# New instruction lists for all engines of an adaLN transformer block, with fewer idle transposes on TensorE

### Which function is being tuned?

```python
# x (32, 256, 128), c (32, 128), 16 heads of 8, feed-forward width 352
mod = (silu(c) @ wmod).reshape(32, 6, 1, 128)
sa, ca, ga, sb, cb, gb = (mod[:, i] for i in range(6))
ga, gb = sign(ga) * max(|ga|, 0.25), sign(gb) * max(|gb|, 0.25)
h = layernorm(x) * (1 + ca) + sa
q, k, v = h @ Wq + bq, h @ Wk + bk, h @ Wv + bv      # each viewed as (b, head, 8, 256)
attn = softmax(einsum('bhdt,bhds->bhts', k, v) * temperature)
x = x + ga * einsum('bhdt,bhts->bhds', q, attn).reshape(b, 256, 128)
h = layernorm(x) * (1 + cb) + sb
# fp4_linear: both operands rounded to FP4 with one scale per 16 neighbours
x = x + gb * fp4_linear(silu(fp4_linear(h, w_gate)) * fp4_linear(h, w_up), w_down)
```

### Which lines change?

The operations stay, with few exceptions of who does them; their order in all five lists is new, and so are the PSUM banks. The calls of `keep_warm` go from 45 with 128 transposes to 5 with 48: 34 ahead of the first data, 8 after the first scores of batch 1 and 6 after the first scores of batch 3. In the tail, ScalarE and TensorE have the same operations in new order, and some quantising steps move between VectorE and GpSimd. The loads are asked for in another order. ScalarE takes over half of the zeroing of `select`, and copies Q of batch 1.

```diff
 # loads on SyncE
-            load_x(0); load_x(1); load_x(3); load_x(2); load_ff(0); load_bias(); load_ff(2); load_w_qkv()
-            load_ff(1); load_gates_w(); sp.wait_ge(v_hi_done, 2); store_split(1, 1, 0); sp.wait_ge(k_hi_done, 2)
+            load_x(0); load_x(1); load_bias(); load_ff(1); load_gates_w(); load_w_qkv(); load_x(3); load_ff(0)
+            load_ff(2); load_x(2); sp.wait_ge(v_hi_done, 2); store_split(1, 1, 0); sp.wait_ge(k_hi_done, 2)
 # GpSimd, the end of its list
-            rstd2_pow(2)._wait_ge(variance2_done, 3); hid_scale(1, 0)._wait_ge(hid_max_done, 3); q_scaled_part(3, 2)
-            pool.wait_ge(hid_transpose_done, 1); hid_y(1, 0)._wait_ge(hid_recip_done, 3)
...
-            hid_sub(1, 1)._wait_ge(dve_hid_add_done, 2); h2_scale(3)._wait_ge(h2_max_done, 4)
-            hid_rescale(1, 1)._wait_ge(pool_hid_sub_done, 3); hid_rescale(1, 0); h2_y(3)._wait_ge(h2_recip_done, 4)
-            hid_sub(2, 0)._wait_ge(dve_hid_add_done, 4); hid_rescale(2, 1)._wait_ge(dve_hid_sub_done, 2)
-            hid_rescale(2, 0)._wait_ge(pool_hid_sub_done, 4); hid_rescale(3, 1)._wait_ge(dve_hid_sub_done, 4)
+            hid_y(1, 0)._wait_ge(hid_recip_done, 3); hid_scale(1, 1)._wait_ge(hid_max_done, 4)
+            h2_add(2)._wait_ge(h2_magic_done, 3); hid_y(1, 1)._wait_ge(hid_recip_done, 4)
+            h2_rescale(2)._wait_ge(dve_h2_sub_done, 1); hid_add(1, 0)._wait_ge(hid_magic_done, 3)
+            rstd2_pow(3)._wait_ge(variance2_done, 4); hid_rescale(1, 0)._wait_ge(dve_hid_sub_done, 1); hid_add(1, 1)
+            h2_scale(3)._wait_ge(h2_max_done, 4); hid_sub(1, 1)._wait_ge(pool_hid_add_done, 4)
+            hid_rescale(1, 1)._wait_ge(pool_hid_sub_done, 3); pool.wait_ge(hid_max_done, 5)
+            hid_scale(2, 1)._wait_ge(pool_hid_rescale_done, 4); hid_rescale(2, 0)._wait_ge(dve_hid_sub_done, 2)
+            hid_add(2, 1); hid_sub(2, 1)._wait_ge(pool_hid_add_done, 5)
+            hid_rescale(2, 1)._wait_ge(pool_hid_sub_done, 4)
 # TensorE, the beginning of its list
-            keep_warm(16, 3)._wait_ge(make_ident_done, 1); keep_warm(8, 2)
-            x_transpose(0)._wait_ge(dve_normalise1_done, 1); pe.wait_ge(w_mod_loaded, 16)
-            condition()._wait_ge(condition_silu_done, 1); keep_warm(8, 3); keep_warm(2, 3)
+            keep_warm(10, 5)._wait_ge(make_ident_done, 1); keep_warm(8, 1); keep_warm(16, 4)
+            pe.wait_ge(w_mod_loaded, 16); condition()._wait_ge(condition_silu_done, 1)
+            x_transpose(0)._wait_ge(pool_normalise1_done, 1); gates_ps()._wait_ge(w_gates_loaded, 16)
...
-            scores(0, 8); scores(0, 14)._wait_ge(exps_done, 9); keep_warm(10, 6)
...
-            keep_warm(2, 6); scores(0, 12)._wait_ge(exps_done, 13); q_proj(3); scores(1, 1)._wait_ge(exps_done, 14)
...
-            scores(1, 0)._wait_ge(exps_done, 16); keep_warm(2, 6); pe.wait_ge(k_loaded[1][1], 16)
...
+            keep_warm(8, 5)._wait_ge(dve_ff_out_done, 1); pe.wait_ge(k_loaded[1][1], 16)
...
+            scores(3, 3)._wait_ge(exps_done, 45); keep_warm(6, 6)._wait_ge(silu_done, 1)
 # TensorE, the end of its list
-            down_proj(0, 1); keep_warm(2, 0); keep_warm(2, 0); h2_transpose(2)._wait_ge(pool_h2_rescale_done, 3)
-            gate_proj(2, 0)._wait_ge(act_h2T_out_done, 2); gate_proj(2, 1); up_proj(2, 0); up_proj(2, 1)
-            keep_warm(2, 4); keep_warm(2, 4); hid_transpose(1, 1)._wait_ge(pool_hid_rescale_done, 3)
...
-            down_proj(2, 0)._wait_ge(hidT_out_done, 6); keep_warm(2, 3); keep_warm(2, 1); keep_warm(2, 3)
-            keep_warm(2, 3); keep_warm(2, 3); keep_warm(2, 6); hid_transpose(3, 0)._wait_ge(dve_hid_rescale_done, 1)
+            gate_proj(3, 0)._wait_ge(act_h2T_out_done, 3); gate_proj(3, 1); up_proj(3, 0); up_proj(3, 1)
+            hid_transpose(2, 0)._wait_ge(pool_hid_rescale_done, 5); pe.wait_ge(silu_done, 8)
+            down_proj(2, 0)._wait_ge(hidT_out_done, 5); pe.wait_ge(times_up_done, 8)
+            hid_transpose(2, 1)._wait_ge(pool_hid_rescale_done, 6); down_proj(2, 1)._wait_ge(hidT_out_done, 6)
+            hid_transpose(3, 0)._wait_ge(dve_hid_rescale_done, 1)
+            hid_transpose(3, 1)._wait_ge(dve_hid_rescale_done, 2); down_proj(3, 0)._wait_ge(hidT_out_done, 7)
             down_proj(3, 1)._wait_ge(hidT_out_done, 8)
```

More of the change, by code:

```diff
@@ L43 @@
 MAGIC = 2.0 ** 22
[L47 to L54, removed]
+XT_BANK, KV_BANK = (5, 6, 4, 5), (5, 4, 5, 6)
+Q_BANK, MIX_BANK = (6, 6, 4, 7), (5, 6, 7, 6)
+H2T_BANK = (7, 7, 7, 7)
+DOWN_BANK = ((7, 7), (5, 5), (7, 7), (0, 4))
+GATE_BANK = ((6, 6), (5, 4), (5, 7), (1, 7))
+UP_BANK = ((4, 4), (7, 5), (4, 6), (2, 0))
+HIDT_BANK = ((3, 6), (2, 6), (6, 0), (1, 6))
+COND_BANK, GATES_BANK, FFW_BANK = 7, 4, (5, 4, 5)
 def adaln_block(nc, x, w_qkv, b_rows, columns, w_ffn, wmod, out):
@@ L147, in adaln_block @@
[L147 to L152, removed]
@@ L153, in adaln_block @@
-        dve_q_out_done, dve_residual1_done, exps_done, ff_add_done = (
-            sem(n) for n in ("dve_q_out_done", "dve_residual1_done", "exps_done", "ff_add_done"))
+        act_h2T_out_done, act_h_out_done, act_q_out_done, act_zero_select_done = (
+            sem(n) for n in ("act_h2T_out_done", "act_h_out_done", "act_q_out_done", "act_zero_select_done"))
+        biases_hi_done, condition_done, condition_silu_done, condition_tanh_done = (
+            sem(n) for n in ("biases_hi_done", "condition_done", "condition_silu_done", "condition_tanh_done"))
@@ new lines, in adaln_block @@
+        down_proj_done, dve_ff_out_done, dve_ff_scale_done, dve_h2_add_done = (
+            sem(n) for n in ("down_proj_done", "dve_ff_out_done", "dve_ff_scale_done", "dve_h2_add_done"))
+        dve_h2_rescale_done, dve_h2_scale_done, dve_h2_sub_done, dve_h_out_done = (
+            sem(n) for n in ("dve_h2_rescale_done", "dve_h2_scale_done", "dve_h2_sub_done", "dve_h_out_done"))
+        dve_hid_add_done, dve_hid_rescale_done, dve_hid_scale_done, dve_hid_sub_done = (
+            sem(n) for n in ("dve_hid_add_done", "dve_hid_rescale_done", "dve_hid_scale_done", "dve_hid_sub_done"))
@@ L155, in adaln_block @@
+        dve_hid_y_done, dve_normalise1_done, dve_q_out_done, dve_q_scaled_done = (
+            sem(n) for n in ("dve_hid_y_done", "dve_normalise1_done", "dve_q_out_done", "dve_q_scaled_done"))
+        dve_q_scaled_part_done, dve_residual1_done, exps_done, ff_add_done = (
+            sem(n) for n in ("dve_q_scaled_part_done", "dve_residual1_done", "exps_done", "ff_add_done"))
         ff_exponent_done, ff_magic_done, ff_max_done, ff_recip_done = (
@@ L158, in adaln_block @@
             sem(n) for n in ("ff_rescale_done", "ff_sub_done", "ff_transpose_done", "ff_y_done"))
-        first_stacks_done, gate1_done, gate_proj_done, gates_floor_done = (
-            sem(n) for n in ("first_stacks_done", "gate1_done", "gate_proj_done", "gates_floor_done"))
+        first_stacks_done, gate1_done, gate_proj_done, gates_done = (
+            sem(n) for n in ("first_stacks_done", "gate1_done", "gate_proj_done", "gates_done"))
         gates_ps_done, gates_signed_done, h2_exponent_done, h2_magic_done = (
@@ L181, in adaln_block @@
[L181 to L192, removed]
+        pool_hid_y_done, pool_normalise1_done, pool_q_scaled_done, pool_q_scaled_part_done = (
+            sem(n) for n in ("pool_hid_y_done", "pool_normalise1_done", "pool_q_scaled_done", "pool_q_scaled_part_done"))
@@ new lines, in adaln_block @@
+        pool_residual1_done, pool_zero_k_done, pool_zero_select_done, q_proj_done = (
+            sem(n) for n in ("pool_residual1_done", "pool_zero_k_done", "pool_zero_select_done", "q_proj_done"))
+        residual2_done, row_sums_inv_done, row_sums_inv_part_done, rstd1_pow_done = (
+            sem(n) for n in ("residual2_done", "row_sums_inv_done", "row_sums_inv_part_done", "rstd1_pow_done"))
+        rstd2_pow_done, scale2_done, scaled_norm2_done, scores_done = (
+            sem(n) for n in ("rstd2_pow_done", "scale2_done", "scaled_norm2_done", "scores_done"))
@@ new lines, in adaln_block @@
+        shift2_done, shift_and_scale_done, shifted_norm2_done, silu_done = (
+            sem(n) for n in ("shift2_done", "shift_and_scale_done", "shifted_norm2_done", "silu_done"))
+        stack_out_done, stats1_rows_done, stats2_rows_done, tanh_done = (
+            sem(n) for n in ("stack_out_done", "stats1_rows_done", "stats2_rows_done", "tanh_done"))
+        times_up_done, up_proj_done, v_hi_done, v_lo_done = (
+            sem(n) for n in ("times_up_done", "up_proj_done", "v_hi_done", "v_lo_done"))
@@ L193, in adaln_block @@
+        variance1_done, variance2_done, x_transpose_done, zero_bias_done = (
+            sem(n) for n in ("variance1_done", "variance2_done", "x_transpose_done", "zero_bias_done"))
         ident_zeroed, wd_T_copied = (
@@ L431, in shift2, with h2_y, h2_sub, hid_scale @@
                 return nc.gpsimd.tensor_tensor(halves(h2[:, :]), h2_c[:, :, :], both(mod_bc[:, b, 1, :]), ALU.add).then_inc(shift2_done, 1)
+            def h2_y(b):
```

(119 more changed lines are left out.)

649 lines of the change are left out of this document (268 added, 381 removed).

### Where does the old version spend its time?

The page is one execution under the profiler, slowest core; times in us unless marked ns, Lnnn a source line. Parts: engine busy times, 40 slices in busy tenths (PEclk is TensorE's granted clock), DMA queues, the critical chain, the costliest instruction groups (busy, mean ns, idle before and its releaser), DMA issues.

```text
span 114.8 us, 2231 instructions; the slowest of 8 cores (112.2 to 114.8 us)
## 1 busy us (share of the span) xinstructions
PE 101.5 (88%) x699; PEld 70.6 (61%) x699; DVE 98.6 (86%) x265; ACT 79.8 (70%) x295; POOL 59.1 (52%) x95
## 2 busy tenths in 40 slices
PE   3969996999999999986999897999998895999790
PEld 3958574767787944564446474455554764858670
DVE  0889999868469879697999999999999999999940
ACT  3939686968497997999999999999990131333030
POOL 6894994950880200156141368997966647062110
PEclk9999997555555569999999999999999999999998
DMA  2993093459300189992955000000000001000021
GB/s 48 189 241 111 3 312 86 158 147 275 125 1 0 49 49 158 294 318 61 254 134 164 0 0 0 0 0 9 0 0 0 6 0 46 0 0 0 0 91 49
DMA packets 9479, 9.70 MB, mean 84 GB/s; under 512 B 886, under 2 KB 8824, under 8 KB 9468
## 3 DMA queue, kind: packets, MB, share of 16 engines
q1 hardware_dynamic: 9180, 9.43, 31.3%
q10 hardware_dynamic: 288, 0.13, 0.5%
HBM read 5.89 MB, written 3.68 MB: 83 GB/s over the span
## 4 chain that ended last, share of the span: by engine, by line
DVE 48%; PE 27%; ACT 11%; DMA 5%; issue 3%; SPq 2%
DVE neg_max L764 12%; ACT probs L576 5%; ACT probs L578 5%; PE banks L1147 5%; DMA b_raw<-b_rows 4%; PE banks L1121 4%; PE banks L1125 3%; PE banks L1086 3%; PE banks L1096 3%; DVE hid L865 3%; DVE hid_am L870 2%; DVE hid_q L894 2%; DVE hid_q L247 2%; DVE silu_g L851 2%; PE banks L1067 2%
## 5 line engine op out<-in xcount | busy, mean ns | idle before, releaser
L764 DVE TENSOR_REDUCE neg_max<-banks 128x2 f32<-128x512 f32 x64 | 41.7, 677 | 5.3 <-PE banks L1122 3.9
L576 ACT ACTIVATE probs<-banks,neg_max 128x256 f32<-128x256 f32 x64 | 33.6, 525 | 5.3 <-DVE neg_max L764 5.2
L578 ACT ACTIVATE probs<-banks,neg_max 128x256 f32<-128x256 f32 x64 | 33.7, 527 | 0.0
L1125 PE MATMUL banks<-v_stack,k_stack 128*128 128x256 f32 x48 | 18.5, 390 | 3.0 <-ACT probs L578 2.8
L1147 PE MATMUL banks<-probs,q_z 128*32 128x256 f32 x256 | 18.8, 402 | 0.4 <-POOL q_z L485 0.3
L1125 PEld LDWEIGHTS banks<-v_stack,k_stack 128*128 128x128 f32 x48 | 9.7, 202 | 14.1 <-ACT probs L578 12.1
L1067 PE MATMUL banks<-ident 128*128 128x128 f32 x83 | 17.9, 316 | 0.0
L578 ACT ACTIVATION_READ_ACCUMULATOR probs<-banks,neg_max 128x1 f32 x64 | 16.7, 262 | 0.0
L576 ACT ACTIVATION_READ_ACCUMULATOR probs<-banks,neg_max 128x1 f32 x64 | 16.4, 256 | 0.0
L1126 PE MATMUL banks<-v_stack,k_stack 128*128 128x256 f32 x48 | 13.9, 295 | 0.0
L1065 PE MATMUL banks<-ident 128*128 128x128 f32 x45 | 12.0, 290 | 1.8 <-POOL ident L342 1.8
(11 more groups left out here) (150 smaller groups left out, 220.0 us busy)
## 6 DMA issues: line engine op xcount, KB each, us to landing
split_dram<-kv_hi SPq DMA_DIRECT2D x6, 256.0 KB, 3.0
split_dram<-kv_lo SPq DMA_DIRECT2D x6, 256.0 KB, 3.6
v_stack<-split_dram SPq DMA_DIRECT2D x3, 512.0 KB, 4.4
k_stack<-split_dram SPq DMA_DIRECT2D x12, 128.0 KB, 3.7
mod_bc<-mod_dram SPq DMA_DIRECT2D x4, 256.0 KB, 7.5
x_in<-x SPq DMA_DIRECT2D x4, 128.0 KB, 3.6
w_ff<-w_ffn SPq DMA_DIRECT2D x2, 192.0 KB, 4.7
out<-out_t SPq DMA_DIRECT2D x3, 128.0 KB, 1.8
```

Source lines behind the costliest of these rows:

```text
L576: first = nc.scalar.activation(probs[p][:, h, 0, :], scores_of(j)[:, 0, :], ACT.Exp, bias=neg_max[:, p, n:n + 1], accum_out=row_sum[:, p, ...
L578: nc.scalar.activation(probs[p][:, h, 1, :], scores_of(j)[:, 1, :], ACT.Exp, bias=neg_max[:, p, n + 1:n + 2], accum_out=row_sum[:, p, h, 1 ...
L764: return nc.vector.tensor_reduce(neg_max[:, b % 2, 2 * j:2 * j + 2], scores_of(j), AX.X, ALU.max, negate=True).then_inc(max_one_done, 1)
L1125: first = nc.tensor.matmul(to[:, 0, :], k_stack[p][:, h, 0:128], v_stack[p][:, g, :], start=True, stop=True)
```

### How long did it take before?

| | |
|---|---|
| time, median of 2 runs | 116.26 us (116.26 to 116.27) |
| profiled execution, its own time | 116.52 us |
| its span on the slowest core (core 7) | 114.8 us |
| spans of the 8 cores | 112.2 to 114.8 us |
| mean granted TensorE clock of the cores | 0.893 (core 7) to 0.966 (core 3) |
| busy on core 7: TensorE, VectorE, ScalarE, GpSimd | 101.5, 98.6, 79.8, 59.1 us |

### What was expected?

TensorE at the lower clock was taken to bound about 18 to 42 us, VectorE about 85 us to the end. The sum was 116.3 - 2.9 saved + 1.7 for the clock = 115.1 us, range 112.0 to 118.4.

### What happened to the run time?

Change in run time: +4.5%.

The change made the kernel slower: 122.22 us median (120.97 to 125.53) against 116.55 us (115.64 to 117.58) for the kernel before in the same rounds, a ratio of 1.045 (95% interval 1.037 to 1.053). The forecast was 115.1 us with 112.0 to 118.4. In some executions the cores of one die run longer at a lower clock (in the profiled one of the changed kernel by 1.2%); the medians hold these too, while the ratios leave them out, so two medians don't divide to their ratio.

What follows compares the result with a forecast made beforehand.

Steps and rivals of the forecast that it cites:

- the idle transposes between the scores stand in the way: Slow front stretch: ten idle transposes on the chain cost 2.3 us, two pairs 0.9; eight remain, 1.8; about 1.4 us saved.
- the clock may fall in the tail: Tail without its 54 idle transposes: projections and other TensorE work may take twice as long, about half hidden; 1.7 us weighed.
- moving quantising steps from VectorE to GpSimd saves 1.0 us: Tail: three 352-column additions and one multiplication leave VectorE, a rescale and small parts come back; about 1.0 us net saved.
- an earlier request for biases and weights gives 0.5 us: Start of the kernel: biases and gate weights are asked for earlier, put at 0.5 us saved.
- The strongest rival: Tail at lower clock from its beginning, last two batches exposed, twice 2.8 us, front saving lost: 119 us; over 2% slower 0.23.

### Why was the prediction wrong?

- **That the idle transposes between the scores stand in the way, and that taking them out saves about 1.4 us.** This step failed, with its sign. The chain did run over a group of ten of them for 2.3 us, in a stretch where TensorE is at 1.2 GHz. But with only the 40 transposes between the scores taken out of the kernel before, only some 0.8 us was gained in that stretch (17.9 us instead of 18.7 from the first score maximum of batch 0 to that of batch 1), two new stretches at 0.50 appeared (51.2 to 58.0 and 71.6 to 78.5 us on core 0), and the kernel came out 3.2% slower (0.3 to 6.2) at 121.96 us. The changed kernel has a new stretch at 0.50 near 50 us on all cores (50.2 to 57.1 us on core 0), which the prediction did not have, and its stage from batch 0 to batch 1 took 19.3 us. A busy span on the chain is a cost only if what it keeps up is worth nothing.
- **That the clock may fall in the tail, at a price of about 1.7 us.** This step was right in its mechanism, and near in size, though the 1.7 us was a price after weighing and not the cost of the fall itself. The clock fell on all the cores, and the four projections of batch 3 took 3.9 to 4.6 us instead of 2.6. With the 54 transposes of the tail taken out of the kernel before, the time rose by 1.7% (1.0 to 2.3), 2 us; with 54 put into the tail of the changed kernel, the clock stayed at 1.00 and the part from batch 3 on shrank from 50.2 to 48.5 us. The Trainium skill, in "TensorE: Matmul & The Clock Gate", section "What's actually happening", says that the throttled state is the default and that activity releases it. These traces agree: 0.50 and 1.00 are the only levels in them, and idle transposes were activity enough to hold 1.00.
- **That moving quantising steps from VectorE to GpSimd saves 1.0 us.** This step failed. The tally of operations was near: what moved away took 2.4 us on core 0 and what came back 1.5, 0.9 net. But from the first score maximum of batch 3 on, where VectorE is the limit, its busy time rose from 41.7 to 43.6 us, and it was 43.9 with the clock restored. Two steps of batch 1 (0.65 us) had slipped behind that point, and instructions that stayed took longer, above all the four products that write `h`, 2.66 us instead of 1.97. The work of the whole span did fall, from 98.6 to 97.7 us on the slowest core of each kernel, but ahead of batch 3, where VectorE isn't the limit.
- **That an earlier request for biases and weights gives 0.5 us.** No gain showed: the first maximum came at 16.7 us (median of the cores), against 16.1 before.
- **The strongest rival, put at 119 us.** Its terms don't give that time: 116.3 us and twice 2.8 for the projections, less only the 1.0 and 0.5 us that it leaves standing, is 120.4. Added up so, it is nearer to the 122.22 us measured. But what it assumed did not happen: the clock in the tail fell only at 98.5 to 103.4 us, with the projections of batch 2 done, and on the slowest core the slow stretch in the front was shorter than before (24.6 to 38.3 us on core 4 now, 18.6 to 42.5 on core 7 before).
- **What was not in the prediction: the store of the low part of K of batch 2.** It now stands behind both stores of V, two loads and the first store of batch 3. On core 4 it goes out at 35.4 us, takes 8.3 us to land, and TensorE waits 2.2 us for the K stack that hangs on it. Put forward alone, it took the ratio from 1.045 to 1.029 (1.015 to 1.043).

**The main cause** is that TensorE is no longer kept busy in its thin places and falls to 1.2 GHz, in the tail and near 50 us, together with that late store, which delays batch 2. With 72 idle transposes put back into the changed kernel, 54 in the tail and 18 near 50 us, and that one store moved forward, it came out 0.7% over the kernel before (0.1 to 1.2) instead of 4.5%. The tail's 54 transposes alone took 1.9 points off and the store alone 1.6. These two sizes are rough, since the intervals (1.012 to 1.039 and 1.015 to 1.043) touch or overlap that of the changed kernel (1.037 to 1.053). For the store there is a closer comparison: with the 72 transposes in both, the kernel took 120.06 us without the early store and 117.47 with it, and no run of the one reached into the runs of the other.

What remains behind the first maximum of batch 3 is about 2 us more VectorE work. Part of it is made up ahead: in the kernel with the 72 transposes and the early store the slowest core begins batch 3 at 66.6 us, and the latest one at 67.3, where it was 68.9 in the kernel before. That this work makes the last 0.7% rests on the stretches of the traces; no run moved it back, and on the slowest core a last fall of the clock from 66.3 to 69.7 us has a part in it. Why the VectorE instructions took longer is open. How much the 18 transposes near 50 us are worth in the changed kernel is open too, since the run that had them without the early store came out at 0.7 to 4.9% over.

### What carries over to other kernels?

Where a list leaves TensorE with short, frequent gaps, because each step waits for another engine, idle transposes in the gaps are part of the schedule: price their removal by the real matmuls behind them at the lower clock, not by their own time on the chain. When work is moved between engines, sum it only in the stage in which the engine is the limit, and compare the durations of what stays there too; the 0.9 us fewer over the whole span bought nothing here. And when the order of one engine's transfers changes, follow for each buffer the last store that its load hangs on.

### What did the runs show of the hardware that was not expected?

- No long pause was needed for the clock to fall. In the changed kernel with the one store moved forward, on core 0, it was at 0.50 in all of 47.6 to 54.4 us, and the gaps of TensorE just ahead were 0.24, 0.41 and 0.41 us. In the tail of the changed kernel on core 4 the longest gap ahead of the fall at 99.7 us was 1.04 us:

```profile
97.02 0.91 PE L1210 MATMUL banks<-wd_gated,hid_T 118*128 118x128 f32 x6 [1.04 <-DVE silu_g L857]
98.24 0.54 PE L1202 MATMUL banks<-ident,hid_q 128*118 128x128 f32 x3 [0.31 <-POOL hid_q L247]
99.36 1.35 PE L1210 MATMUL banks<-wd_gated,hid_T 118*128 118x128 f32 x6 [0.58 <-ACT hid_T L612]
```

- The cores don't go down together. In the kernel before, the low stretch near 30 us ended at 29.6 us on core 3 and at 42.5 us on core 7, and core 7 was the slowest, at 114.8 us against 112.3. Here the core that stayed longest at the lower clock set the time.
- The same VectorE instruction can take three times as long. The second of the two products that write `h` for batch 2 took about 0.35 us in the kernel before and 1.08 to 1.10 us in the changed one, on all eight cores. On core 0, first before, then changed, with what GpSimd did meanwhile (start us, us):

```profile
81.75 0.61 DVE L857 SCALAR_TENSOR_TENSOR h<-h_c,rstd,mod_bc 128x128 f32<-128x128 f32 x2
```

```profile
81.41 1.35 DVE L876 SCALAR_TENSOR_TENSOR h<-h_c,rstd,mod_bc 128x128 f32<-128x128 f32 x2
81.49 1.13 POOL L455 TENSOR_TENSOR wd_gated<-wd_T,mod_bc 118x384 f32<-118x384 f32 x1
```

Both engines read `mod_bc` there. In the kernel before, GpSimd was idle at this product of batch 2, while the one of batch 3, which ran beside a GpSimd instruction, took 0.94 us on core 0. That the one causes the other is not shown by a run.
